# Reordered copies, centring and gate steps in a two-layer gated cross-attention kernel, with the first norm factor applied in the exponential

### What is the reference?

```python
x = x + tanh(g_xattn[0]) * cross_attention(layernorm(x), ctx, 8 heads of 64)      # 4 x 512 tokens, 32 keys
x = x + tanh(g_ffn[0])   * top2_scaled_relu_ffn(layernorm(x))                     # 128 -> 512 -> 128
x = x + tanh(g_xattn[1]) * cross_attention(layernorm(x), ctx, 16 heads of 8, mask)
x = x + tanh(g_ffn[1])   * top4_of_8_swiglu_experts(layernorm(x))

def layernorm(x): return (x - mean(x)) / sqrt(var(x) + 1e-5)
def cross_attention(x, ctx): return softmax((x @ Wq) @ (ctx @ Wk).T * scale) @ (ctx @ Wv) @ Wo
```

### What was edited?

- First attention: ScalarE copies the 128x512 scores in one piece without the 1/std factor. The factor is the scale of the exponential, which becomes two instructions of 128x256. The row maximum is therefore taken of unscaled scores.
- First attention, order: the scores of step 2 come between the two halves of the folded V product on TensorE. On ScalarE the transposed copy of unit 2 comes after the copy of the second attention's keys and values, tanh of the gains comes at step 1, and the rounding of the first feed-forward weights is at steps 5 and 6, not 3. Statistics of unit 2 come earlier on VectorE.
- The centring of the second Wq: its sum stays on VectorE but comes earlier; the factor and the subtraction go to ScalarE at step 1.
- Second attention: the last unit's folded V product goes to bank 5 and no longer waits for the last gate step; its copy comes one step earlier.
- Expert gate of unit 0: logits, their copy, the transposition back, the exponential and the top-4 steps each come one step earlier.

```diff
...
         LANES = 4 * ROWS // KEYS
-        STATS_AT = ({1: 2, 3: 3}, {5: 2 * UNITS + 2, 6: 2 * UNITS + 3, 8: 2 * UNITS + 4})
+        STATS_AT = ({3: 3}, {5: 2 * UNITS + 2, 6: 2 * UNITS + 3, 8: 2 * UNITS + 4})
         AGGR_AT = ({2: 2, 4: 3}, {6: 2 * UNITS + 2, 7: 2 * UNITS + 3, 9: 2 * UNITS + 4})
         XT_AT = ({2: 2, 4: 3, 7: 4}, {2: 2 * UNITS + 2, 6: 2 * UNITS + 3, 12: 2 * UNITS + 4})
-        TAIL_GLT, TAIL_GLT_SB, TAIL_GL, TAIL_EXP, TAIL_WT = 15, 16, 16, 17, 18
-        TAIL_GATES = {17: (0, 1, 2), 18: (3, 4, 5, 6, 7, 8)}
+        TAIL_GLT, TAIL_GLT_SB, TAIL_GL, TAIL_EXP, TAIL_WT = 14, 15, 15, 16, 18
+        TAIL_GATES = {16: (0, 1, 2), 17: (3, 4, 5, 6, 7, 8)}
+        LOW_AT = (XT_AT[0], {4: 2 * UNITS + 2, 8: 2 * UNITS + 3, 13: 2 * UNITS + 4})
         LN_AT, C_AT = 10, 3
+        ROUND0_AT = 5, 6
         TOP_STEPS = 9
         G0_PARTS = slice(0, 1), slice(1, UNITS)
...
             def round_high(n):
                 act_e.wait_ge(in_ew[n], 16)
-                if n == 0:
+                nc.scalar.activation(ewh[:, (n - 1) * PER_LOAD:n * PER_LOAD, :],
+                                     raw[RAW_OF[n]][:, 0:PER_LOAD * CCOLS].rearrange("p (c n) -> p c n", c=PER_LOAD),
+                                     ACT.Copy).then_inc(raw_rounded, 1)
+
+            def round_first(part):
+                act_e.wait_ge(in_ew[0], 16)
+                if part == 0:
                     nc.scalar.activation(ff0h[:, W20:WG0], raw[0][:, W20:WG0], ACT.Copy)
+                else:
                     nc.scalar.activation(ff0h[:, WG1:], raw[0][:, WG1:FF0COLS], ACT.Copy).then_inc(raw_rounded, 1)
-                else:
-                    nc.scalar.activation(ewh[:, (n - 1) * PER_LOAD:n * PER_LOAD, :],
-                                         raw[RAW_OF[n]][:, 0:PER_LOAD * CCOLS].rearrange("p (c n) -> p c n", c=PER_LOAD),
-                                         ACT.Copy).then_inc(raw_rounded, 1)
             def normalise(tiles):
...
                 u, k = divmod(t, PER_UNIT)
                 if i == 1 and k == 0:
                     act_e.wait_ge(ln_inv, 2 * UNITS + u + 1)
+                if i == 0 and t % UNIT_STEPS[0] == 0:
+                    act_e.wait_ge(ln_inv, t // UNIT_STEPS[0] + 1)
                 act_e.wait_ge(s_sub[i], t + 1)
                 if i == 0:
-                    last = nc.scalar.activation(SC[t % 6], SC[t % 6], ACT.Exp)
+                    u, w = t // UNIT_STEPS[0], HEADS[0] * KEYS
+                    for n in range(PER_STEP[0]):
+                        k = t * PER_STEP[0] % PER_UNIT + n
+                        last = nc.scalar.activation(SC[t % 6][:, n * w:(n + 1) * w], SC[t % 6][:, n * w:(n + 1) * w],
+                                                    ACT.Exp, scale=rs[:, u, k:k + 1])
                 else:
                     last = nc.scalar.activation(SC[t % 6], SC[t % 6], ACT.Exp, scale=rs[:, 2 * UNITS + u, k:k + 1])
                 last.then_inc(p_exp[i], 1)
+
+            def centre_wq1():
+                c = float(HEAD_DIM[1]) ** -0.5
+                act_e.wait_ge(w_step, 2)
+                nc.scalar.activation(wsum1[:, 1:2], wsum1[:, 0:1], ACT.Copy, scale=-c / D).then_inc(wq1_mean, 1)
+                act_e.wait_ge(wq1_mean, 1)
+                nc.scalar.activation(wq1c[:], wq1_sb, ACT.Identity, scale=c, bias=wsum1[:, 1:2]).then_inc(wq1_c, 1)
             def early_scores_out(s):
                 act_e.wait_ge(s_ps[1], s + 1)
...
                 for s in range(STEPS[i] + LAG_PT):
                     if s < STEPS[i] and (i == 0 or s >= EARLY):
                         u = s // UNIT_STEPS[i]
-                        if i == 0 and s % UNIT_STEPS[i] == 0:
-                            act_e.wait_ge(ln_inv, u + 1)
                         act_e.wait_ge(s_ps[i], s + 1)
                         if s >= 6:
                             act_e.wait_ge(pt_ps[i], s - 5)
-                        if i == 0:
-                            w = HEADS[0] * KEYS
-                            for n in range(PER_STEP[0]):
-                                k = s * PER_STEP[0] % PER_UNIT + n
-                                last = nc.scalar.activation(SC[s % 6][:, n * w:(n + 1) * w],
-                                                            BANK[2 + s % 2][:, n * w:(n + 1) * w], ACT.Identity,
-                                                            scale=rs[:, u, k:k + 1])
-                        else:
-                            last = nc.scalar.activation(SC[s % 6], score_bank(i, s)[:], ACT.Copy)
-                        last.then_inc(s_sb[i], 1)
+                        nc.scalar.activation(SC[s % 6], score_bank(i, s)[:], ACT.Copy).then_inc(s_sb[i], 1)
                         if i == 0 and s == 1:
                             transposed_high(1)
+                            centre_wq1()
+                            act_e.wait_ge(in_small, 48)
+                            nc.scalar.activation(tg[:], gains, ACT.Tanh).then_inc(tanh_done, 1)
                         if i == 1 and s - 1 in XT_AT[1]:
                             transposed_high(XT_AT[1][s - 1])
                     if i == 1 and s == TAIL_GLT_SB:
...
                     if i == 1 and s == STEPS[1] + LAG_PT - 1:
                         silu_of(0, 0)
+                    if i == 1 and s == VW_AT + 1:
+                        ffn_tail(UNITS - 1, 2)
                     t = s - LAG_PT
                     if t >= 0:
...
                     if i == 1 and s in (LN_AT, LN_AT + 1):
                         normalise((0, 1) if s == LN_AT else (2, 3))
                     if i == 0:
-                        if s in XT_AT[0]:
+                        if s in XT_AT[0] and s != 2:
                             transposed_high(XT_AT[0][s])
                         if s in (C_AT + 1, C_AT + 3):
                             centred_high((s - C_AT) // 3)
...
                             act_e.wait_ge(kv1_ps, 1)
                             nc.scalar.activation(kv1[:], BANK[7][:, 0:2 * ROWS].rearrange("p (i n) -> p i n", i=2),
                                                  ACT.Copy).then_inc(kv1_done, 1)
-                        if s == 3:
-                            act_e.wait_ge(in_small, 48)
-                            nc.scalar.activation(tg[:], gains, ACT.Tanh).then_inc(tanh_done, 1)
-                        if s == 3:
-                            round_high(0)
+                            transposed_high(XT_AT[0][s])
+                        if s in ROUND0_AT:
+                            round_first(ROUND0_AT.index(s))
                         if s == DRAIN:
                             relu_high(0)
                         if s == DRAIN + 1:
...
                             transposed_high(UNITS + 1)
                         if s == DRAIN + 2:
                             round_high(1)
-                    if i == 1 and s == VW_AT + 2:
-                        ffn_tail(UNITS - 1, 2)
                     if i == 1 and s == TAIL_EXP:
                         gate_exp(0)
...
                     nc.scalar.activation(GH[1][:, u, :], BANK[5][:], ACT.Copy).then_inc(g_hi[1], 1)
                 if part == 2:
                     act_e.wait_ge(vw_ps[1], u + 1)
-                    bank = AUX if u == UNITS - 1 else BANK[5]
-                    nc.scalar.activation(VW[1][:, 4 * u:4 * u + 4, :], bank[:].rearrange("p (c n) -> p c n", c=4),
+                    nc.scalar.activation(VW[1][:, 4 * u:4 * u + 4, :], BANK[5][:].rearrange("p (c n) -> p c n", c=4),
                                          ACT.Copy).then_inc(vw_sb[1], 1)
                 if part == 1:
...
                 nc.vector.scalar_tensor_tensor(wq0_sb, wsum0[:, :, None].to_broadcast([ROWS, 4, D]), -1.0 / D, wq0_sb,
                                                ALU.mult, ALU.add).then_inc(wq0_c, 1)
-            def centre_wq1():
+            def sum_wq1():
                 dve.wait_ge(in_square, 16)
                 nc.vector.reduce_sum(wsum1[:, 0:1], wq1_sb, AX.X).then_inc(w_step, 1)
-                dve.wait_ge(w_step, 2)
-                nc.vector.tensor_scalar(wsum1[:, 1:2], wsum1[:, 0:1], 1.0 / D, None, ALU.mult).then_inc(w_step, 1)
-                dve.wait_ge(w_step, 3)
-                nc.vector.tensor_scalar(wq1c[:], wq1_sb, wsum1[:, 1:2], float(HEAD_DIM[1]) ** -0.5, ALU.subtract,
-                                        ALU.mult).then_inc(wq1_c, 1)
             def centred_low(part):
                 dve.wait_ge(w1_hi, part + 1)
...
                         largest(i, s)
                     if i == 0 and s == 1:
                         transposed_low(1)
+                        norm_stats(2)
                     if s in AGGR_AT[i]:
                         norm_aggregate(AGGR_AT[i][s])
                     t = s - LAG_SUM
...
                     if 0 <= t < STEPS[i]:
                         dve.wait_ge(p_sum[i], t + 1)
                         nc.vector.reciprocal(srec[:, t % 6, :], ssum[:, t % 6, :]).then_inc(p_rec[i], 1)
```

(27 more changed lines are left out.)

### What does the profiler show before the change?

One profiled execution on the slowest core, in us unless ns is written; L12 is line 12 of the kernel. 1 busy time (PEld: TensorE's weight loads), 2 busy tenths in 40 slices (PEclk: granted clock), 3 DMA queues, 4 the chain that ended last, 5 costly groups with the idle time before them and its releaser, 6 DMA issues.

```text
span 332.8 us, 5493 instructions
## 1 busy us (share of the span) xinstructions
PE 320.4 (96%) x1714; PEld 263.4 (79%) x1714; DVE 241.6 (73%) x637; ACT 208.5 (63%) x379; POOL 213.6 (64%) x189
## 2 busy tenths in 40 slices
PE   8989999998998998999999999999999999999995
PEld 7778977787877986887788887788887878888883
DVE  4789788988996775665975666885666786666664
ACT  3697668656878864755565755556666555555553
POOL 4588598998899807665654665663665564666661
PEclk9999999999999999999999999999999999999999
DMA  7400272100000008000025000008100007300000
GB/s 241 183 1 3 79 262 94 65 2 0 2 1 2 0 29 265 4 0 3 0 89 209 32 0 0 0 14 273 40 0 0 0 0 213 114 2 0 2 0 33
DMA packets 8936, 18.77 MB, mean 56 GB/s; under 512 B 1139, under 2 KB 1620, under 8 KB 8916
## 3 DMA queue, kind: packets, MB, share of 16 engines
q1 hardware_dynamic: 8484, 17.87, 16.2%
q10 hardware_dynamic: 432, 0.66, 0.5%
HBM read 17.40 MB, written 1.11 MB: 56 GB/s over the span
## 4 chain that ended last, share of the span: by engine, by line
PE 69%; DVE 16%; POOL 5%; ACT 4%; issue 3%; DMA 2%; DVEq 0%; POOLq 0%; ACTq 0%
PE bank L1218 13%; PE bank L1220 13%; PE bank L1219 13%; PE bank L1587 7%; PE bank L1589 6%; PE bank L1588 6%; DVE smax L916 2%; DVE act_lo L1019 2%; DVE ssum L929 2%; DVE stats L818 2%; PE bank L1318 1%; DVE X L891 1%; POOL arena L429 1%; POOL arena L424 1%; DVE xt_lo L908 1%
## 5 line engine op out<-in xcount | busy, mean ns | idle before, releaser
L1042 DVE TENSOR_TENSOR bank<-arena,bank 128x512 f32<-128x512 f32 x95 | 66.0, 694 | 62.0 <-POOL arena L499 60.4
L662 ACT ACTIVATE arena<-bank 128x512 f32<-128x512 f32 x95 | 56.8, 598 | 60.6 <-PE bank L1220 60.2
L499 POOL TENSOR_TENSOR arena<-arena 128x512 f32<-128x512 f32 (+1 forms) x47 | 60.8, 1293 | 43.3 <-ACT arena L662 43.3
L1218 PE MATMUL bank<-xt_hi,ewh 128*128 (+2 forms) x193 | 76.7, 397 | 0.0
L1220 PE MATMUL bank<-xt_hi,ewl 128*128 (+2 forms) x193 | 75.4, 391 | 0.0
L1219 PE MATMUL bank<-xt_lo,ewh 128*128 (+2 forms) x193 | 74.9, 388 | 0.0
L731 ACT ACTIVATE act_hi<-bank 128x512 fp32r<-128x512 f32 x95 | 56.9, 599 | 13.7 <-DVE bank L1042 8.9
L1194 DVE TENSOR_TENSOR act_lo<-bank,act_hi 128x512 fp32r<-128x512 f32 x95 | 64.9, 683 | 0.4
L1220 PEld LDWEIGHTS bank<-xt_hi,ewl 128*128 128x128 f32 x193 | 36.2, 188 | 8.2
L1219 PEld LDWEIGHTS bank<-xt_lo,ewh 128*128 128x128 f32 x193 | 36.3, 188 | 7.6
L1218 PEld LDWEIGHTS bank<-xt_hi,ewh 128*128 128x128 f32 x193 | 36.3, 188 | 7.2
(11 more groups left out here) (187 smaller groups left out, 568.4 us busy)
## 6 DMA issues: line engine op xcount, KB each, us to landing
arena<-gate_scratch SPq DMA_DIRECT2D x16, 256.0 KB, 6.4
ew_raw<-ew_dram SPq DMA_DIRECT2D x4, 576.0 KB, 3.8
arena<-ew_dram SPq DMA_DIRECT2D x4, 576.0 KB, 4.7
g_hi<-gate_scratch SPq DMA_DIRECT2D x8, 256.0 KB, 3.4
g_lo<-gate_scratch SPq DMA_DIRECT2D x8, 256.0 KB, 4.8
vw<-gate_scratch SPq DMA_DIRECT2D x4, 256.0 KB, 5.6
X<-x_dram SPq DMA_DIRECT2D x3, 256.0 KB, 4.9
out_dram<-X SPq DMA_DIRECT2D x3, 256.0 KB, 2.0
```

What stands on the lines that cost most here:

```text
L499: nc.gpsimd.tensor_tensor(silu[0:rows, r, :], silu[0:rows, r, :], wb[n][0:rows, :], ALU.mult).then_inc(silu_gated, 1)
L662: nc.scalar.activation(silu[:, j % 3, :], hbank(j)[:], ACT.Silu).then_inc(silu_done, 1)
L1042: nc.vector.tensor_tensor(vbank(j)[:], silu[:, j % 3, :], vbank(j)[:], ALU.mult).then_inc(act_done, 1)
L1218: nc.tensor.matmul(out_, h, mh, start=True, stop=False)
```

### How fast was the old version?

| | before |
|---|---|
| median of 3 runs | 334.88 us |
| the profiled execution | 334.62 us |
| its span | 332.8 us |
| TensorE (PE) busy | 320.4 us, 96% |
| weight loads (PEld) busy | 263.4 us, 79% |
| VectorE (DVE) busy | 241.6 us, 73% |
| ScalarE (ACT) busy | 208.5 us, 63% |
| GpSimd (POOL) busy | 213.6 us, 64% |
| chain that ended last | PE 69%, DVE 16%, POOL 5%, ACT 4%, issue 3%, DMA 2% |
| granted TensorE clock | 1.00 in every stretch |

### Faster or slower?

New time over old: 0.9953, so close to no change.

| | before | after |
|---|---|---|
| median of 20 runs each | 336.0 us (334.73 to 337.99) | 334.21 us (333.46 to 336.46) |
| the profiled execution | 334.62 us | 333.56 us |
| its span | 332.8 us | 331.8 us |
| ratio after / before | | 0.9953, 95% interval 0.9938 to 0.9968 |

The change is worth 1.6 us of 336.0 us by the ratio, and 1.0 us by the two profiled spans. The profiled executions of before and after both hold the full clock throughout.

A forecast was written before the change was run, and what follows sets the result against it. No TensorE work is removed; only gaps close, with GpSimd and TensorE setting the first attention's pace. First attention 1.3, second attention 0.5 and gate 1.2 us sum to 3.0 us: 334.9 - 3.0 = 331.9 us, range 330.2 to 334.0 us.

The forecast's parts named there:

- First attention, forecast 1.3 us: First attention: earlier scores of step 2 and the moved centring close 1.3 us of 2.5 us of GpSimd holes.
- The norm factor, forecast to cancel: First attention, ScalarE: the single copy of scores and the doubled exponential about cancel.
- The stages between pass a lead on: Stages between and after the three places: unchanged TensorE and VectorE work, so a gap closed in front shifts everything behind it.
- TensorE's wait for the gate step, forecast 0.5 us: Second attention: TensorE's wait of 0.61 us for the gate step goes, counted as 0.5 us.
- The expert gate, forecast 1.2 us won: Gate: weights about 2 us earlier, table load sooner, wait of 0.98 us mostly gone; 1.2 us together.
- The way to the other side that was named: ScalarE's longer first-attention list and the earlier gate exponential lose time: about 337 us; slower by over 0.5% given chance 0.05.
- Its first half: First attention: ScalarE's list gets longer where it is tight, and each of the eight steps loses about 0.3 us.
- Its second half: Gate: the earlier gate exponential holds the next probability copy back; no size of its own.

### Why the direction was right and the size wrong

The main cause of the measured outcome: the first attention wins 1.7 us, the second attention's start 0.3 us, and the early expert gate gives 1.0 us of it back, mostly because its three logits products stand ahead of the last scores in TensorE's list. The first and the last of these were shown by putting them back; the 0.3 us were not tried alone. Forecast were 3.0 us (334.9 to 331.9 us); measured are 1.6 us by the ratio 0.9953 (0.9938 to 0.9968) and 1.0 us by the profiled spans, with a median of 334.21 us, outside the range of 330.2 to 334.0 us. By the spans the sum is 1.7 + 0.3 - 1.0 = 1.0 us; by the forecast it was 1.3 + 0.5 + 1.2 = 3.0 us. So the first attention gave 0.4 us more than forecast, the wait 0.2 us less and the gate 2.2 us less; the direction came out right because the front won more than the gate lost, not because each step was right.

- **First attention, forecast 1.3 us: right in mechanism, too small.** The claim was that GpSimd's holes of 1.70 us and 0.76 us came from late scores and from the centring on VectorE, and would close. From GpSimd's first subtraction to the inverse root that opens the first feed-forward stage the time fell from 27.16 to 25.45 us, 1.71 us. With the scores of step 2 put back alone it was 26.22 us, so their order makes 0.77 us; with the centring put back alone it was 26.27 us, so that makes 0.82 us; 0.12 us are left for the rest, not tried one by one. The two holes are 2.46 us together and both closed, so 0.75 us came back as smaller holes of GpSimd elsewhere, those that grew most by 0.35 and 0.28 us (1.09 us instead of 0.74 us ahead of the first normalisation, 1.02 us instead of 0.74 us ahead of the last). The 1.3 us allowed for more loss than that; whether the later copy of unit 2 makes it was not tried.
- **The norm factor, forecast to cancel: right.** One copy of 0.58 us for two that took 0.84 us, two exponentials that take 0.9 us together for one of 0.63 us. With the factor put back into the copy the same stretch took 25.47 us against 25.45 us.
- **The stages between pass a lead on: right.** The lead at the inverse root, 1.7 us, is still 1.7 us at the first subtractions of the second attention (75.15 against 76.86 us).
- **TensorE's wait for the gate step, forecast 0.5 us: it gave 0.3 us.** The wait of 0.61 us went, and the lead, counted from GpSimd's first subtraction, rose from 1.71 us to 2.02 us by the subtraction of step 12. It rises where the kernel before had a hole of 0.30 us on GpSimd (84.31 us). The move to another bank brought a new wait of 0.60 us, of a transposition for the copy out of that bank, about half of which the transposition would have had for its normalisation anyway. No run put this move back alone, so the 0.3 us rest on the two traces.
- **The expert gate, forecast 1.2 us won: it cost 1.0 us. This is the step that failed.** The prediction read the gate's chain alone: "everything up to the gate weights starts a step earlier, about 2 us", with the table load sooner and the wait of 0.98 us at the first gated chunk mostly gone. Two things are wrong in it. First, the logits' three products (108.63 to 109.41 us) came ahead of the last scores, on a stretch in which each step's scores start a chain of copy, maximum, subtraction and exponential. The copy of the last scores waited 1.34 us on ScalarE (0.57 us without the gate's moves) and held back the exponential of step 14; the transposition of probabilities 14 came 10.16 us after GpSimd's subtraction of step 12, against 9.11 us before. With the logits moved directly behind the last scores and nothing else changed, the rest of the kernel from that subtraction took 226.5 us instead of 227.6 us, the same as before the change and as with the whole gate put back. By the lowest spans of the repeated runs this move gives 0.7 us (331.6 to 330.9 us) and the whole gate put back 1.1 us (330.5 us). Second, on VectorE the step number moved but the place did not: between the last sum of step 15 and the top-4 steps there stands only one residual in either kernel, so the gate still starts behind that sum. It started 10.99 us after the subtraction of step 12 with the moves and 10.25 us without them. The weights came not 2 us earlier but 0.76 us later by the same count (14.18 against 13.42 us in the kernel before), the table load 1.23 us later (12.83 against 11.60 us), and the wait at the first gated chunk fell only from 0.98 to 0.68 us.
- **The way to the other side that was named: seen in one half, small.** Its first half, a longer ScalarE list in each step of the first attention, did not come: that stretch became shorter. Its second half did: ScalarE stood 2.13 us in front of the gate's exponential, with the copy of probabilities 14 behind it. With the exponential and the top-4 steps put back alone that wait was 0.66 us, but the end came only 0.2 us sooner (0.3 us by the lowest spans). With the whole change TensorE waited just 0.24 us there for one of ScalarE's copies (119.52 us), and with this put back it does not. What was not named is the order in TensorE's own list.

With the gate put back alone the kernel takes a span of 330.9 us and 0.9912 (0.9878 to 0.9945) of the time before. That interval overlaps that of the whole change; it is the traces and the lowest spans that tell the kernels apart.

The Trainium skill, "ScalarE: Activation LUTs", section "What ACT_TABLE_LOAD costs", gives 1283 ns for the load and about 1380 ns for a drain with it. The trace agrees on the load (1.28 us); of a drain it shows nothing here, since the load begins at 117.08 us, right behind the copy that started at 116.49 us and took 0.58 us, and the next activation starts at 118.38 us, 1.30 us after it.

### What carries over to other kernels?

Before a piece of work is moved to an earlier step, look in the list of each engine it touches at what it now stands in front of: here 0.8 us of products ahead of the last link of a pipelined chain cost 0.7 to 1.0 us, and directly behind that link little or nothing. On an engine whose list has nothing between the old and the new place, a smaller step number moves nothing; the release that it waits for sets its start. Here a gain of 1.7 us at the front arrived whole behind 37 us of stages that had not changed, so cut the trace at fixed instructions and take the difference stretch by stretch, since two opposite effects of a microsecond hide each other in one median.

### What did the runs show of the hardware?

Three of the eight profiled executions (the kernel before, the changed kernel and six variants of it) have a dip of TensorE's granted clock in the first feed-forward stage, and it costs about 1.2 us: GpSimd's subtraction of step 12 in the second attention starts 92.98 to 93.02 us after its first one instead of 91.83 us. Windows of the changed kernel with only the gate's exponential and top-4 steps put back, then of the changed kernel (start:end, length, busy time and instructions of PE, PEld, DVE, ACT, POOL, then granted clock, DMA share, GB/s):

```profile
42.00:46.00 4.00, 3.94 (x23) 3.17 (x22) 3.69 (x21) 3.71 (x7) 3.62 (x3) 1.00 0.61 240
46.00:48.00 2.00, 1.61 (x13) 1.55 (x13) 2.00 (x6) 1.06 (x3) 2.00 (x2) 0.87 0.74 198
48.00:50.00 2.00, 2.00 (x10) 1.90 (x10) 0.93 (x8) 1.09 (x2) 2.00 (x2) 0.50 0.24 97
50.00:52.00 2.00, 2.00 (x9) 1.59 (x8) 1.90 (x9) 0.30 (x1) 2.00 (x3) 0.77 0.77 228
```

```profile
42.00:46.00 4.00, 3.95 (x24) 3.15 (x22) 3.67 (x21) 3.56 (x6) 3.61 (x3) 1.00 0.65 256
46.00:48.00 2.00, 1.60 (x15) 1.55 (x15) 2.00 (x6) 1.31 (x3) 2.00 (x2) 1.00 0.67 187
48.00:50.00 2.00, 2.00 (x14) 1.73 (x14) 1.49 (x9) 1.09 (x2) 2.00 (x2) 1.00 0.27 108
```

Up to 47.5 us the two run alike, with a stretch of TensorE less busy than those around it: between 46.5 and 47.5 us it is busy for 0.61 us in one and 0.60 us in the other. In one the clock falls at about 47.5 us to 0.50 of full speed, 1.2 of 2.4 GHz, and comes back by 51 us; in the other it does not fall. The Trainium skill, "TensorE: Matmul & The Clock Gate", Part 1, names these two levels as the clock gate's two states; the window with 0.50 agrees, and those with 0.87 and 0.77 are read as mixtures of the two. The three traces with the dip have a mean granted clock of 0.994 or 0.995 over the whole execution. A mean of 0.995 or less was recorded in 24 of 48 executions of the kernel before that were repeated beside the experiments, in 20 of the 56 of the six variants, and in 4 of the 20 of the changed kernel. So the dip seems more frequent in the kernel before, and that would make up part of the difference between the ratio and the spans: the medians of the executions above 0.995 are 334.9 us before and 333.7 us after, 1.2 us apart. The dip is not all of the scatter. The 20 times of the changed kernel lie in groups (ten from 333.46 to 333.73 us, eight from 334.68 to 335.06 us, two above), and of the eight in the second group four have a mean clock of 0.995, three of 0.998 and one of 1.00; what delayed the others is open.

The second finding is the centring: the subtraction with a column operand on a 128x128 tile took VectorE 1.09 us, and ScalarE 0.40 us. In both traces that have it on VectorE it lies over one GpSimd instruction of about 1.05 us and ends some 0.08 us after it (26.04 + 1.09 = 27.13 against 26.00 + 1.05 = 27.05 us with the centring put back; 28.15 against 28.06 us in the kernel before), while VectorE's other instructions on 128x512 take 0.7 us beside a busy GpSimd. ScalarE's 0.40 us (12.90 us) lie beside a busy GpSimd too (12.42 to 14.48 us). That VectorE waited for GpSimd is suggested by this, not shown. The Trainium skill, "SBUF — State Buffer", section "SBUF: two separate sides", says that a VectorE instruction in a two-port mode and a GpSimd instruction exclude each other for the whole length of whichever came first. Both traces agree with that rule as far as they go: GpSimd's instruction started 0.04 us ahead and VectorE's ended some 0.08 us after it. In which mode VectorE's instruction ran no trace shows.
